# Windowed attention: score products of two steps issued together on alternating 32-row groups

### Which function is being tuned?

```python
qkv = (xn @ w_qkv).reshape(B, L, 3, 16, 16)        # 16 heads of 16
# blocks of 64 queries; each sees its own block of keys and the one before
scores = jnp.einsum('bhnqd,bhnkd->bhnqk', qb, k_kv) * scale   # 64 x 128 a block
scores = jnp.where(_band_mask(nb), scores, NEG_INF)
attn = jax.nn.softmax(scores, axis=-1)
ob = jnp.einsum('bhnqk,bhnkd->bhnqd', attn, v_kv)
out = ob.transpose(0, 2, 1, 3).reshape(B, L, D) @ w_out
```

### What does the change do?

The scores of steps t+2 and t+3 are issued at the end of each even step t, block by block with the two steps in turn, so that neighbouring products lie on two different 32-row groups. Scores have three banks: even steps use bank 0, odd steps bank 1 or 2 in turn. Value products keep one bank and wait until both readers of the group before are done. One semaphore counts finished scores in place of two.

```diff
-        psS = [ps("a_psS0"), ps("a_psS1")]
+        psS = [ps(f"a_psS{i}") for i in range(3)]
+        bank_of = (0, 1, 0, 2)
-        psO = [ps("a_psO0"), ps("a_psO1")]
+        psO = ps("a_psO")
...
-                        alone(dve, s_done[t % 2], b * STEPS + t // 2 + 1)
+                        alone(dve, s_done, b * BS + t + 1)
...
-                if not (first and t < 2):
+                if not (first and t == 0):
                     pe.wait_ge(max_done, (b * BS + t - 1) * BLK)
+                mt, half = s // (2 * GRP), s // GRP % 2
                 for j in range(BLK):
                     blk = half * BLK + j
-                    ins = pe.matmul(psS[t % 2][:, j * P:(j + 1) * P],
-                                    qz[u][rows, mt, blk, :, :].rearrange("p s t -> p (s t)"),
-                                    kT[u][rows, mt, blk * WIN:blk * WIN + 2 * WIN], start=True, stop=True)
-                ins.then_inc(s_done[t % 2], 1)
+                    for i in range(2):
+                        c = (s + i) % GRP
+                        rows = slice(32 * c, 32 * c + 32)
+                        ins = pe.matmul(psS[bank_of[(t + i) % 4]][:, j * P:(j + 1) * P],
+                                        qz[u][rows, mt, blk, :, :].rearrange("p s t -> p (s t)"),
+                                        kT[u][rows, mt, blk * WIN:blk * WIN + 2 * WIN], start=True, stop=True)
+                        if j == BLK - 1:
+                            ins.then_inc(s_done, 1)
 
             def steps(b, ts, first, last):
                 for t in ts:
-                    if t < BS - 1 or t == BS - 1 and not last:
-                        scores(b, t + 1, first)
...
-                        if not (first and g < 2 * GRP):
-                            pe.wait_ge(o_free, n - 1)
+                        if not (first and g < GRP):
+                            pe.wait_ge(o_free, n)
...
+                    if t % 2 == 0 and (t < BS - 2 or t == BS - 2 and not last):
+                        scores(b, t + 2, first)
```

More of the change, by code:

```diff
@@ L826, in attention_phase @@
         shift_in = m.shift_in
-        s_done = two("a_s_done")
+        s_done = sem("a_s_done")
         max_done, exp_done, rsum_done, norm_done = (sem(f"a_{n}") for n in ("max", "exp", "rsum", "norm"))
@@ L874, in lagged, with group_out @@
             return None if first and t < lag else t - lag
-        def group_out(r):
-            return psO[r][:, :].rearrange("p (n s t) -> p n s t", n=BLK, s=2)
+        def group_out():
+            return psO[:, :].rearrange("p (n s t) -> p n s t", n=BLK, s=2)
         def o_cols(parts, g):
@@ L1001, in steps @@
                             act.wait_ge(o_low, n - 1)
-                        act.activation(of[:, r, :, :], group_out(r)[:, :, 0, :], ACT.Copy, scale=parity[:, 0:1])\
+                        act.activation(of[:, r, :, :], group_out()[:, :, 0, :], ACT.Copy, scale=parity[:, 0:1])\
                             .then_inc(o_even, 1)
@@ L1050, in steps @@
                             dve.tensor_tensor_reduce(
-                                out=pr[:, r, j, :], in0=psS[t % 2][:, j * P:(j + 1) * P],
+                                out=pr[:, r, j, :], in0=psS[bank_of[t % 4]][:, j * P:(j + 1) * P],
                                 in1=m.mask[:, band, :], scale=-(DH ** -0.5), scalar=BIG,
@@ L1090, in steps @@
                         dve.wait_ge(o_even, b * (BS // GRP) + g // GRP + 1)
-                        dve.scalar_tensor_tensor(of[:, r, :, :], group_out(r)[:, :, 1, :], parity[:, 1:2],
+                        dve.scalar_tensor_tensor(of[:, r, :, :], group_out()[:, :, 1, :], parity[:, 1:2],
                                                  of[:, r, :, :], ALU.mult, ALU.add).then_inc(o_free, 1)
@@ L1156, in scores @@
                 u, s = t // STEPS % 2, t % STEPS
-                mt, half, rows = s // (2 * GRP), s // GRP % 2, slice(32 * (s % GRP), 32 * (s % GRP) + 32)
                 if s == 0:
@@ L1187, in steps @@
                     if g is not None and g < BS and g % GRP == GRP - 1:
-                        s, r, n = g % STEPS, g // GRP % 2, b * (BS // GRP) + g // GRP
+                        s, n = g % STEPS, b * (BS // GRP) + g // GRP
                         mt, half = s // (2 * GRP), s // GRP % 2
@@ L1203, in steps @@
                                 heads = slice(mt * P + 32 * c, mt * P + 32 * (c + 1))
-                                ins = pe.matmul(psO[r][32 * c:32 * (c + 1), j * P:(j + 1) * P],
+                                ins = pe.matmul(psO[32 * c:32 * (c + 1), j * P:(j + 1) * P],
                                                 v[:, blk // 2, heads], pT[:, (g - GRP + 1 + c) % PTR, j, :],
```

### Where does the old version spend its time?

One profiled execution on the slowest core, in us unless ns is written; L12 is line 12 of the kernel. 1 busy time (PEld: TensorE's weight loads), 2 busy tenths in 40 slices (PEclk: granted clock), 3 DMA queues, 4 the chain that ended last, 5 costly groups with the idle time before them and its releaser, 6 DMA issues. The chain is left out here.

```text
span 858.6 us, 18861 instructions
## 1 busy us (share of the span) xinstructions
PE 773.4 (90%) x5805; PEld 660.9 (77%) x5805; DVE 534.5 (62%) x1888; ACT 485.0 (56%) x1503; POOL 424.6 (49%) x714
## 2 busy tenths in 40 slices
PE   3553499999999999999999999999999899999995
PEld 2243389797988979798888978787878688888884
DVE  7699153635444363545435168888877588888895
ACT  2442191735538182644637078878787477777772
POOL 3446730604233150513330068777777467777893
PEclk9966699999999999999999979999999699999998
DMA  8450431413123141413210121222222203030311
GB/s 271 159 184 0 145 98 44 134 49 121 62 85 98 47 143 37 134 49 122 61 37 0 51 92 36 72 72 73 76 75 77 69 21 124 27 100 26 100 57 39
DMA packets 50941, 70.12 MB, mean 82 GB/s; under 512 B 4784, under 2 KB 43440, under 8 KB 50864
## 3 DMA queue, kind: packets, MB, share of 16 engines
q1 hardware_dynamic: 44368, 52.37, 18.9%
q0 software_dynamic: 6144, 16.79, 6.7%
q10 hardware_dynamic: 352, 0.04, 0.0%
HBM read 48.28 MB, written 16.78 MB: 76 GB/s over the span
## 5 line engine op out<-in xcount | busy, mean ns | idle before, releaser
L951 POOL TENSOR_SCALAR a_p<-a_p,a_rsum 128x128 f32<-128x128 f32 x512 | 199.5, 407 | 77.3 <-DVE a_rsum L1057 75.5
L1020 ACT ACTIVATE a_p<-a_p,a_nmax 128x128 f32<-128x128 f32 x512 | 198.0, 391 | 37.6 <-DVE a_nmax L1050 37.1
L692 DVE TENSOR_TENSOR m_hl<-m_hf,m_hh 128x512 fp32r<-128x512 f32 x128 | 114.7, 908 | 90.7 <-ACT m_hh L649 90.7
L1050 DVE CUSTOM_DVE_ANT_0 a_p<-a_psS,mask 128x128 f32<-128x128 f32 x512 | 118.2, 286 | 50.0 <-issue 25.7
L55 PE MATMUL m_psY<-m_w2h,m_hh 128*128 128x256 f32 x512 | 145.0, 283 | 0.0
L55 PE MATMUL m_psY<-m_w2l,m_hh 128*128 128x256 f32 x512 | 143.9, 281 | 0.0
L55 PE MATMUL m_psY<-m_w2h,m_hl 128*128 128x256 f32 x512 | 143.8, 281 | 0.0
L645 ACT ACTIVATE m_hf<-m_psF,b1T 128x512 f32<-128x512 f32 x128 | 88.2, 689 | 78.4 <-PE m_psF L55 51.7
L55 PE MATMUL m_psF<-m_xh,w1h 128*128 128x512 f32 x256 | 103.5, 404 | 12.5 <-DVE m_hl L692 11.0
L613 POOL CAST m_w2h<-raw 128x2048 fp32r<-128x2048 f32 x8 | 15.2, 1898 | 185.6 <-PE m_psY L55 185.6
L55 PE MATMUL m_psF<-m_xl,w1h 128*128 128x512 f32 x256 | 101.8, 398 | 0.0
(11 more groups left out here) (188 smaller groups left out, 1496.0 us busy)
## 6 DMA issues: line engine op xcount, KB each, us to landing
raw<-in_L_ffn_w SPq DMA_DIRECT2D x16, 1024.0 KB, 5.3
y_scratch<-y SPq DMA_DIRECT2D x64, 128.0 KB, 1.7
n_xin<-in_L_attn_x SPq DMA_DIRECT2D x8, 512.0 KB, 7.8
xn_scratch<-n_xn SPq DMA_DIRECT2D x8, 512.0 KB, 2.9
xnr<-xn_scratch SPq DMA_DIRECT2D x8, 512.0 KB, 3.9
a_res<-in_L_attn_x SPq DMA_DIRECT2D x8, 512.0 KB, 3.6
out<-a_res SPq DMA_DIRECT2D x8, 512.0 KB, 3.4
b2b<-in_L_ffn_b SPq DMA_DIRECT2D x8, 128.0 KB, 7.2
```

The source lines that it names most:

```text
L692: dve.tensor_tensor(hl[:, u // HC, u % HC, :], hf[:, u % FR, :], hh[:, u // HC, u % HC, :].bitcast(fp32), ALU.subtract).then_inc(hl_done, 1)
L951: pool.tensor_scalar(e, e, rsum[:, r, j:j + 1], 0.0, ALU.mult, ALU.add).then_inc(norm_done, 1)
L1020: act.activation(e, e, ACT.Exp, scale=-1.0, bias=nmax[:, r, j:j + 1], accum_out=sums[:, r, j:j + 1]).then_inc(exp_done, 1)
L1050: dve.tensor_tensor_reduce(out=pr[:, r, j, :], in0=psS[t % 2][:, j * P:(j + 1) * P], in1=m.mask[:, band, :], scale=-(DH ** -0.5), scalar=B ...
```

### How fast was the old version?

| what | before |
|---|---|
| time, median of 3 | 862.01 us (860.7 to 862.67) |
| span of the profiled execution | 858.6 us |
| TensorE busy (PE) | 773.4 us, 90% |
| VectorE busy (DVE) | 534.5 us, 62% |
| ScalarE busy (ACT) | 485.0 us, 56% |
| GpSimd busy (POOL) | 424.6 us, 49% |
| score products, share of the last chain | 16% |
| row maximum, 512 instructions of 286 ns | 118.2 us |

### Did it help?

The kernel now needs 6.2% less time.

The changed kernel takes 808.15 us (807.31 to 809.49), against 862.34 us for the kernel before in the same comparison: a ratio of 0.938, 95% interval 0.935 to 0.941. That is 54 us less. The forecast of 829 us had the direction right and the size too small; 808 lies just under its range.

The account below looks back on a forecast made before the run. TensorE bounds attention; alternating rows frees 33 to 67 us, VectorE caps the gain at some 45 us, and about three quarters of that, 33 us, arrives, giving 829 us, range 810 to 850.

Parts of the forecast that it names:

- That TensorE set the pace in attention before the change: Attention stage: TensorE is the bound, busy all 40 us in the stretch at 720 us, VectorE 33, ScalarE and GpSimd 31.
- That alternating rows would save TensorE 0.26 to 0.52 us a step: Score products in attention: two row groups in turn free 0.26 to 0.52 us of each step, 33 to 67 us over 128 steps.
- a record of 70 to 103 ns: Score products: alternating two row groups brings a record from 135 ns down to between 70 and 103 ns.
- The cap by VectorE: Attention stage: VectorE, next in line and busy 82% and 90% in two stretches, limits how much TensorE saving shortens the steps.
- the 45 us: Attention stage: the most that VectorE lets go, some 45 us, with about 300 us at TensorE's pace.
- the factor of three quarters: Attention stage: with the engines tied by waits, about three quarters of the 45 us arrives, 33 us.
- That VectorE comes next: Attention stage: TensorE time taken out of a step shortens it until VectorE, next in line, fills the step.
- That one wait for a pair of steps and a single bank for value products cost nothing: Attention steps: row-maximum wait asks for the same step as before; the value bank's readers follow one step later, next products four.
- That TensorE, no longer full, might lose its clock: Attention stage: TensorE stops long enough to lose its clock, as around 670 us; strongest way to a slower end, slower 0.09.
- The prediction's slower end, 893 us: Attention stage: a quarter of the steps at the lower clock, some 2 us longer each, cost 64 us against 33 won.

### Why was the prediction wrong in size?

**The main cause of the gain: score products on two row groups run side by side.** Two steps' scores took TensorE 2.16 us when each step had its own block on one group of 32 rows, and take 1.09 us when records on two groups alternate. Over 64 pairs that is some 68 us of TensorE, and the kernel became 54 us faster. Two runs show that it is the rows. With both steps issued together and in alternate banks, but all on the same rows, a pair took 1.97 us and the kernel 849.8 us. With different rows but one step after the other, it took 1.64 us and 826.9 us. With the rows alternating, it is 1.09 us and 808 us. So of the 54 us some 10 come from joining two blocks into one, and the other 44 from overlap between row groups, part of it already there when the steps are only adjacent. Different banks alone gave no overlap; whether they are needed besides the rows was not run.

The Trainium skill, page "TensorEngine Tiling (Array Packing)", section Key Properties, says that different tiles of the array can load weights and multiply in parallel; the trace agrees, with 0.01 us for eight more records on other rows.

**That TensorE set the pace in attention before the change: right.** It was busy for 40 of 40 us in the middle stretches. Cutting columns of an addition, which took 15 us of work from VectorE in that kernel, left its time alone (ratio 1.000, interval 0.997 to 1.003).

**That alternating rows would save TensorE 0.26 to 0.52 us a step: right in kind, a little low.** It measured 0.54 us a step (2.16 - 1.09, halved). The prediction took the overlap as a record of 70 to 103 ns, by a comparison with transposes and value products. The transposes use all 128 rows and show no overlap of row groups, so that the figure came so near is luck in part. In fact records on two row groups cost hardly more together than one group alone, 68 ns each with the block's fixed part.

**The cap by VectorE: the step that failed.** The prediction said that VectorE lets at most some 45 us go, and that three quarters of it, 33 us, would arrive. The mis-sized term is the 45 us. It came from VectorE's busy share in two stretches, 82 and 90%, over some 300 us. The whole attention stage is 341.6 us long and VectorE worked 269.8 of it, so 72 us were idle, more than the 68 that TensorE could save. The stage became 51.8 us shorter, 0.72 of these 72 us. So the factor of three quarters fits, but no row gave it, and that it fits is luck in part. It stood for waits between the engines, while in the middle stretches (560 to 640 and 680 to 760 us) VectorE was left idle for only 1 us of 40. Most of the 28 us that it still stands idle lie elsewhere: 7 us between 640 and 680 us, at the change of batch, and 13 us behind 760 us.

That VectorE comes next holds. It is busy for 39 of 40 us after the change, and TensorE's transposes wait 6.0 us for its copies, against 1.4 before. With 128 more additions on VectorE it was busy for all 40 us and the changed kernel took 18 us more. Cutting some 13 us of its work gave 6 to 8 us, but the same cut took 13.7 us off GpSimd, busy 37 of 40 us, so the share of each engine in that gain is not shown.

**That one wait for a pair of steps and a single bank for value products cost nothing: nearly right.** TensorE was idle before score products for 3.1 us in all on the row maximum, in seven places, against 1.6 us before. Before value products it was idle 2.2 us, against 1.9, and none of it is put down to the bank's readers.

**That TensorE, no longer full, might lose its clock: it did, but seldom.** The prediction's slower end, 893 us, rested on a quarter of the steps at the lower clock. The granted clock stayed at 0.99 to 1.00 in the middle stretches. Between steps it fell to the lower level (1.2 GHz) in two places where the kernel before kept 1.00: near 520 us, after pauses of 0.36 and 0.91 us with only transposes between them, and near 758 us, after the like with 0.76 and 0.34 us. With the change of batch, where TensorE had stood still for 3.41 us, that makes three places of some 7 us each, 21 us or 7% of the stage, the end of the stage aside. The kernel before had one, of some 17 us, at the change of batch.

### What carries over to other kernels?

When products use only 32 rows, count the time of a whole block, not of a record, and ask what its neighbour occupies: on the same rows each further record cost 111 ns here, on other rows almost nothing, and different banks alone brought no overlap. To size a gain where another engine comes next, take that engine's idle time over the whole stage, and not its share in one or two stretches; here it was filled to within 3% in the middle stretches and to within a tenth over the stage. Then test the new bound by a small cut or addition on that engine in both kernels, and look in the trace whether the edit changed another engine's instructions as well.

### What did the runs show of the hardware that was not expected?

A block of eight 32-row score records between 128-row products cost 0.19 us beside its records (1.08 - 8 x 0.111), and joining two blocks saved that once: the pair on the same rows took 1.97 us against 2 x 1.08. The Trainium skill, page "TensorEngine Tiling (Array Packing)", section Key Properties, says that a change of tiling mode drains the engine; the 0.19 us are in line with it, though no run here takes the change of mode away by itself.

Rows need not alternate record by record to overlap. Eight records on one group followed by eight on another took 1.64 us: the second eight added 0.56 us, where eight more on the same rows added 0.89. So about 0.33 us, three records' time, ran beside the end of the first group. The trace shows how: in all 64 pairs the first group's last record, which signals its end, is the eleventh to start, so three records that were issued behind it started ahead of it.

Cutting an addition on VectorE from 256 to 32 columns made another engine's instructions faster: GpSimd's multiplications went from 405 to 378 ns in the changed kernel, and from 407 to 389 ns in the kernel before.
